# Retention scores from the turned context and a Gram matrix of the head weight, in place of projected keys

## What was changed

`context_phase` no longer projects keys. The turned context goes where the keys went and stays there through the second stage, so its buffer is no longer shared by two chunks. Ahead of the first context transposes TensorE transposes the head weight of each head (`wht`) and multiplies it by itself into `gram`, which is the head weight times its transpose; ScalarE copies both out of PSUM. The second stage projects queries with `gram` instead of the head weight and multiplies them by the turned context. The load of the remaining constants gets a semaphore of its own.

```diff
-    kt_made, v_made = m.sem("kt_made"), m.sem("v_made")
-    kt_kept, v_kept = m.sem("kt_kept"), m.sem("v_kept")
+    v_made, v_kept = m.sem("v_made"), m.sem("v_kept")
-    ct = m.stage[:, 2048:4096].rearrange("p (u c n) -> p u c n", u=2, c=DC)
-    kt = m.rows[:, 0:4096].rearrange("p (h n) -> p h n", h=RH)
+    ct = m.rows[:, 0:4096].rearrange("p (h n) -> p h n", h=RH)
+    wht = m.stage[:, 5120:5376].rearrange("p (h d) -> p h d", h=RH)
+    gram = m.stage[:, 5376:5632].rearrange("p (h d) -> p h d", h=RH)
...
                 if q >= 1:
-                    pe.wait_ge(kt_kept, 2 * q)
-                for h in range(RH):
-                    mm = pe.matmul(ktp[h][:, :], head_w[:, h], ct[:, q % 2, h], start=True, stop=True)
-                mm.then_inc(kt_made, 1)
-                if q >= 1:
                     pe.wait_ge(v_kept, 2 * q)
...
             pe.wait_ge(head_w_in, 32)
+            for h in range(RH):
+                mm = pe.transpose(gp[0][:, h * P:(h + 1) * P], head_w[:, h], ident)
+            mm.then_inc(m.wh_turned, 1)
+            pe.wait_ge(m.wht_kept, 1)
+            for h in range(RH):
+                mm = pe.matmul(gp[1][:, h * P:(h + 1) * P], wht[:, h], wht[:, h], start=True, stop=True)
+            mm.then_inc(m.gram_made, 1)
             transposes(0)
...
-                if q >= 2:
-                    act.wait_ge(v_made, q - 1)
-                act.copy(ct[:, q % 2, 0], turn[q % 2][0][:, :]).then_inc(ct_ready[q % 2], 1)
+                act.copy(ct[:, 0, q * 512:(q + 1) * 512], turn[q % 2][0][:, :]).then_inc(ct_ready[q % 2], 1)
...
-                act.wait_ge(kt_made, q + 1)
-                act.copy(kt[:, 0, q * 512:(q + 1) * 512], ktp[0][:, :]).then_inc(kt_kept, 1)
...
+            act.wait_ge(m.wh_turned, 1)
+            act.copy(wht, gp[0][:, 0:RH * P].rearrange("p (h d) -> p h d", h=RH)).then_inc(m.wht_kept, 1)
+            act.wait_ge(m.gram_made, 1)
+            act.copy(gram, gp[1][:, 0:RH * P].rearrange("p (h d) -> p h d", h=RH)).then_inc(m.gram_kept, 1)
...
-                if q >= 2:
-                    dve.wait_ge(v_made, q - 1)
-                dve.tensor_copy(ct[:, q % 2, 1], turn[q % 2][1][:, :]).then_inc(ct_ready[q % 2], 1)
+                dve.tensor_copy(ct[:, 1, q * 512:(q + 1) * 512], turn[q % 2][1][:, :]).then_inc(ct_ready[q % 2], 1)
...
-                dve.wait_ge(kt_made, q + 1)
-                dve.tensor_copy(kt[:, 1, q * 512:(q + 1) * 512], ktp[1][:, :]).then_inc(kt_kept, 1)
...
-                    mm = pe.matmul(qp[h][:, :], head_w[:, h], xt[:, q % 2, h], start=True, stop=True)
+                    mm = pe.matmul(qp[h][:, :], gram[:, h], xt[:, q % 2, h], start=True, stop=True)
...
-                        mm = pe.matmul(sp_[h][:, 0:P], qt[:, h, k * P:(k + 1) * P], kt[:, h, b * P:(b + 1) * P],
+                        mm = pe.matmul(sp_[h][:, 0:P], qt[:, h, k * P:(k + 1) * P], ct[:, h, b * P:(b + 1) * P],
```

More of the change, by code:

```diff
@@ L181, in context_phase @@
     x_in, head_w_in, w_in, late_in = m.sem("x_in"), m.sem("head_w_in"), m.sem("a_w_in"), m.sem("late_in")
-    m.head_w_in, m.a_w_in, m.late_in = head_w_in, w_in, late_in
+    m.const_in = m.sem("const_in")
+    m.a_w_in, m.late_in = w_in, late_in
     turned, ct_ready = m.sem("ctx_turned"), [m.sem(f"ct_ready{i}") for i in range(2)]
-    kt_made, v_made = m.sem("kt_made"), m.sem("v_made")
-    kt_kept, v_kept = m.sem("kt_kept"), m.sem("v_kept")
+    v_made, v_kept = m.sem("v_made"), m.sem("v_kept")
+    m.wh_turned, m.wht_kept, m.gram_made, m.gram_kept = m.sem("wh_turned"), m.sem("wht_kept"), m.sem("gram_made"), m.sem("gram_kept")
     router_zeroed = m.sem("router_zeroed")
     ctx_tiles = m.weights[:, 0:T * D].rearrange("p (q k d) -> p q k d", q=NCH, k=CH)
-    ct = m.stage[:, 2048:4096].rearrange("p (u c n) -> p u c n", u=2, c=DC)
-    kt = m.rows[:, 0:4096].rearrange("p (h n) -> p h n", h=RH)
+    ct = m.rows[:, 0:4096].rearrange("p (h n) -> p h n", h=RH)
     v = m.rows[:, 4096:8192].rearrange("p (t n) -> p t n", t=T)
+    wht = m.stage[:, 5120:5376].rearrange("p (h d) -> p h d", h=RH)
+    gram = m.stage[:, 5376:5632].rearrange("p (h d) -> p h d", h=RH)
     head_w = m.proj[:, 0:RH * P].rearrange("p (h e) -> p h e", h=RH)
@@ L194, in context_phase @@
     turn = [m.ps[0:2], m.ps[6:8]]
-    ktp, vp = m.ps[2:4], m.ps[4:6]
+    gp, vp = m.ps[2:4], m.ps[4:6]
     ctx_rows = a["ctx_2048"].rearrange("(t p) d -> p t d", p=P)
@@ L208, in _ @@
             sp.dma_start(m.x[:, T // 2:T], x_rows[:, T // 2:T]).then_inc(x_in, 16)
-            sp.dma_start(m.const[:, P:], a["const"][:, P:]).then_inc(head_w_in, 16)
+            sp.dma_start(m.const[:, P:], a["const"][:, P:]).then_inc(m.const_in, 16)
             wg_w = m.proj[:, 256:768].rearrange("p (c n) -> p c n", c=DC)
@@ L245, in products @@
                         at = (k % 2) * D + h * P
-                        mm = pe.matmul(vp[k // 2][:, at:at + P], ct[:, q % 2, h, k * P:(k + 1) * P], head_w[:, h],
+                        mm = pe.matmul(vp[k // 2][:, at:at + P], ct[:, h, (q * CH + k) * P:(q * CH + k + 1) * P], head_w[:, h],
                                        start=True, stop=True)
@@ L339, in retention_scores_phase @@
     ab = m.bias[:, 1024:1280].rearrange("p (h s) -> p h s", h=RH)
-    head_w = m.proj[:, 0:RH * P].rearrange("p (h e) -> p h e", h=RH)
     wg_w = m.proj[:, 256:768].rearrange("p (c n) -> p c n", c=DC)
@@ L389, in _ @@
             pe.wait_ge(m.a_w_in, 64)
+            pe.wait_ge(m.gram_kept, 1)
             transposes(0)
@@ L469, in _ @@
         def _(pool):
-            pool.wait_ge(m.head_w_in, 48)
+            pool.wait_ge(m.const_in, 16)
             find_rstd(m, pool, LN_RETENTION)
```

## The program it belongs to

```python
xh = x.reshape(b, s, h, hd)
kh = k.reshape(b, s, h, hd)
vh = v.reshape(b, s, h, hd)
Q = jnp.einsum('bshd,hde->bshe', xh, Wh)
K = jnp.einsum('bshd,hde->bshe', kh, Wh)
V = jnp.einsum('bshd,hde->bshe', vh, Wh)
scores = jnp.einsum('bshe,bthe->bhst', Q, K) / jnp.sqrt(jnp.float32(hd))
masked = scores * Dn[None, :, :, :]
A = jnp.maximum(jnp.abs(masked.sum(axis=0)), 1.0)
O = jnp.einsum('hst,bthe->bshe', A, V).reshape(b, s, dim)
```

## The kernel as it stood

| what | value |
|---|---|
| time, median of 3 runs | 955.14 us (952.85 to 955.19) |
| span of the profiled execution | 951.8 us |
| TensorE matmul busy | 802.0 us (84%) |
| VectorE busy | 534.9 us (56%) |
| ScalarE busy | 318.0 us (33%) |
| GpSimd busy | 329.1 us (35%) |
| mean granted clock of TensorE | 0.928 of full |
| granted clock from 20 to 26, 26 to 32, 32 to 38, 38 to 44 us | 1.00, 0.79, 0.50, 0.85 |

### Profiler output for the unedited kernel

The page is one execution under the profiler, slowest core; times in us unless marked ns, Lnnn a source line. Parts: engine busy times, 40 slices in busy tenths (PEclk is TensorE's granted clock), DMA queues, the critical chain, the costliest instruction groups (busy, mean ns, idle before and its releaser), DMA issues. The chain is left out here.

```text
span 951.8 us, 13899 instructions
## 1 busy us (share of the span) xinstructions
PE 802.0 (84%) x3856; PEld 518.1 (54%) x3857; DVE 534.9 (56%) x1198; ACT 318.0 (33%) x632; POOL 329.1 (35%) x306
## 2 busy tenths in 40 slices
PE   7797738999999996985999998546999999999920
PEld 5575534666666663453566665335566666666610
DVE  4526861222222220884778776685677777777628
ACT  3124322222222221121565565234322222222217
POOL 0256300111111110056445441102466666666420
PEclk9798977999999998997999999768999999999975
DMA  7710274000000001106300000491122222222239
GB/s 255 300 53 1 69 228 151 22 22 22 22 26 24 26 19 42 58 0 223 131 1 0 0 0 1 125 401 32 55 89 88 87 87 85 88 88 86 68 123 352
DMA packets 46077, 84.53 MB, mean 89 GB/s; under 512 B 5664, under 2 KB 31136, under 8 KB 45792
## 3 DMA queue, kind: packets, MB, share of 16 engines
q1 hardware_dynamic: 36544, 58.21, 17.2%
q0 software_dynamic: 9504, 25.96, 8.5%
HBM read 64.89 MB, written 19.27 MB: 88 GB/s over the span
## 5 line engine op out<-in xcount | busy, mean ns | idle before, releaser
L1854 PE MATMUL psum<-weights,stage 128*128 x320 | 146.1, 600 | 2.0 <-ACT stage L1907 1.7
L1048 POOL DMA_INDIRECT stage<-xn,source x99 | 97.9, 988 | 136.1 <-SPq L1787 56.8
L1120 PE MATMUL psum<-weights,stage 128*128 x304 | 139.7, 604 | 1.0 <-ACT stage L1183 1.0
L1219 DVE TENSOR_TENSOR rows<-psum,rows 128x512 f32<-128x512 f32 x38 | 26.3, 692 | 170.9 <-ACT rows L1174 170.9
L1054 POOL DMA_INDIRECT y<-bias,dest x80 | 79.7, 997 | 64.7 <-DVE bias L1820 52.5
L1799 DVE TENSOR_TENSOR stage<-psum,rows 128x512 f32<-128x512 f32 x80 | 51.6, 686 | 74.8 <-PE psum L1854 74.8
L1854 PEld LDWEIGHTS psum<-weights,stage 128*128 128x128 f32 x320 | 58.4, 193 | 61.4 <-issue 61.4
L1120 PEld LDWEIGHTS psum<-weights,stage 128*128 128x128 f32 x304 | 55.9, 194 | 58.4 <-issue 58.4
L1737 POOL TENSOR_TENSOR weights<-stage,const 128x1024 f32<-128x1024 f32 x32 | 60.2, 1901 | 57.5 <-ACT stage L1669 55.6
L1054 POOL DMA_INDIRECT y<-stage,dest x19 | 18.8, 991 | 173.5 <-ACT stage L1188 173.5
L1875 PE MATMUL psum<-weights,proj 128*128 x320 | 75.9, 380 | 2.1 <-ACT proj L1915 2.1
(11 more groups left out here) (225 smaller groups left out, 1392.3 us busy)
## 6 DMA issues: line engine op xcount, KB each, us to landing
weights<-in_L_ffn_gate_up_proj SPq DMA_DIRECT2D x16, 512.0 KB, 10.6
rows<-y SPq DMA_DIRECT2D x12, 512.0 KB, 8.7
weights<-in_L_ffn_Wg SPq DMA_DIRECT2D x4, 1024.0 KB, 11.0
weights<-in_L_ffn_Wu SPq DMA_DIRECT2D x4, 1024.0 KB, 13.0
xn<-stage SPq DMA_DIRECT2D x8, 512.0 KB, 3.2
weights<-in_L_ffn_Wd SPq DMA_DIRECT2D x4, 1024.0 KB, 9.7
weights<-in_L_ffn_down_proj SPq DMA_DIRECT2D x16, 256.0 KB, 5.6
rows<-_L_ffn_gate_up_proj_bias SPq DMA_DIRECT2D x1, 4096.0 KB, 16.0
```

Source lines behind the costliest of these rows:

```text
L1048: pool.indirect_dma_start(rows_in[:, i], None, a[f"xn{n}"], bass.IndirectOffsetOnAxis(ap=m.source[:, b:b + 1], axis=0)).then_inc(rows_in_s ...
L1120: mm = pe.matmul(ps[:, :], xt[:, c], rhs, start=(c == 0), stop=(c == DC - 1))
L1219: steps.did(dve.tensor_tensor(prod[:, u], g_ps[u][:, :], sig[:, u], ALU.mult))
L1854: mm = pe.matmul(gu[u][:, w], xt[:, u, w, c], rhs, start=(c == 0), stop=(c == DC - 1))
```

## A guess before measuring

VectorE, waiting for all of x, was taken to bound the first stage: 16.2 + 5.5 + 2.4 + 1.0 = 25.1 us instead of 28.3, so the second stage starts 3.2 to 3.5 us sooner; predicted 951.7 us, range 949.0 to 955.0.

## Measured

The kernel needs nearly the same time, 0.26% less.

| what | before | after |
|---|---|---|
| time, median of 20 runs each | 953.96 us (950.53 to 956.49) | 951.62 us (947.45 to 953.67) |
| ratio of after to before, 95% interval | | 0.9974 (0.9961 to 0.9986) |
| profiled execution: its own time | not listed | 953.05 us |
| profiled execution: span, mean granted clock | 951.8 us, 0.928 | 951.2 us, 0.916 |

The kernel is 2.34 us faster by the medians; that is 0.26%, and the interval allows 1.3 to 3.7 us (0.9986 and 0.9961 of 953.96). So the class that the prediction held likeliest, faster by over 0.3%, did not come; the change lies within 0.3%. The profiled execution of after is 1.4 us longer than the median (953.05 and 951.62 us), so its span says less than the stages in it.

A forecast was written before the change was run, and what follows sets the result against it.

The forecast's parts named there:

- faster by over 0.3%: Whole kernel: outcome class for the change's time, given a chance of 0.62; within 0.3% had 0.32, slower by over 0.3% 0.06.
- only part of the 7.5 us of matmuls could be had: First stage: statistics need all of x, landing near 16 us, so the second stage begins only 3.2 to 3.5 us sooner.
- VectorE would work from the arrival of x on without a wait: First stage, from 16.2 us: VectorE does statistics 5.5 us, copies 2.4 us and small operations 1.0 us back to back.
- The sum: End of VectorE's first stage: 16.2 + 5.5 + 2.4 + 1.0 = 25.1 us instead of 28.3.
- the new work on the head weight would be hidden: Before the first context rows: two transposes, two matmuls, two small copies cost nothing, the weight arriving over two microseconds earlier.
- TensorE's idle stretch and its half clock at the start of the second stage would stay: Before the second stage: TensorE's 6.05 us idle stays about as long, so the half clock granted afterwards stays too.
- the lead would pass to the end through stages without a fixed deadline: After the second stage's start: stages follow each other, expert weights load as much sooner, keeping the 3.2 to 3.5 us.
- a loss by the clock: Second stage: longer low clock after a lighter first stage gives back some 3 us; with 0.5 us setup exposed, about 955.5 us.

## Afterwards

### Why the prediction was right, and where its sum was off

Main cause. The kernel is 2.34 us faster because TensorE's sixteen key matmuls paced the first stage, and taking them out let the second stage begin 2.60 us earlier (28.76 instead of 31.36 us). With these matmuls alone put back, their results unused and the copies still gone, the second stage began at 31.84 us and the time was that of before: 953.31 us, ratio 1.0002 (0.9986 to 1.0017). With the key-sized copies alone put back, the second stage began 0.91 us later than with the change, not by their sum of 2.76 us, since three of the four on VectorE fell into its waits for the values; its time, 953.37 us with a ratio of 0.9993 (0.9977 to 1.0008), does not tell whether the copies' removal was worth some of the time too. So the cause is shown for the start of the second stage, and for the time by the kernel with the matmuls put back.

That an earlier start is worth time is borne out by all the kernels together. The kernel before, the changed kernel and six with a further edit to it (matmuls put back, copies put back, statistics reordered, only half of x waited for, a delay in two of them) began the second stage at 31.84, 31.36, 30.05, 29.67, 28.76, 28.07, 27.54 and 25.52 us in one profiled execution each; their ratios to before, in the same order, are 1.0002, 1, 0.9989, 0.9993, 0.9974, 0.9965, 0.9954 and 0.9960. From 31.84 to 27.54 us the time falls by about 1.1 us for each microsecond of start (0.0048 of 953 us for 4.30 us). Neighbours lie within each other's intervals, and the earliest start brought nothing more.

That only part of the 7.5 us of matmuls could be had, because the statistics need all of x and VectorE ends the stage: right. x came at 16.34 us (forecast 16.2), the sixteen statistics took 5.5 us, three copies 0.7 us each, the small operations 0.95 us. With five statistics waiting for the first half of x alone, the second stage started at 25.52 us.

That VectorE would work from the arrival of x on without a wait: this step failed. The sum gave 25.1 us for the end of its last small operation; it was 25.71 us. What was missing is a wait of 1.18 us; the sum was off by only half of that, since it counted 2.4 us of copies and three took 2.0 us, and the operations overlap a little in the trace. VectorE's order keeps TensorE standing 2.39 us ahead of the last value product, which then ran at half clock (granted clock 0.50), 3.61 us against 2.02 us for the chunk before. With the last turned copy moved ahead of the wait for x and the statistics spread 2, 11 and 3, TensorE stood 0.88 us, the product took 2.02 us, VectorE ended at 24.50 us and the time was 948.88 us, ratio to before 0.9954 (0.9939 to 0.997, against 0.9961 to 0.9986 for the change alone).

That the new work on the head weight would be hidden: right; its last matmuls start at 4.62 us and the context's transposes at 5.98 us (6.24 before). That TensorE's idle stretch and its half clock at the start of the second stage would stay: right, 5.75 us instead of 6.05, and 10.3 us at half clock in both.

That the lead would pass to the end through stages without a fixed deadline: by the medians right, 2.34 of 2.60 us. In the two profiled executions it was true only in part. There the lead was 3.23 us at the first router stage and 2.04 us at its end, where the same transposes took 1.97 instead of 1.57 us and the same products 1.08 instead of 0.64 us at half clock; 0.39 us were left at 924 us. The profiled execution of the changed kernel is 1.4 us longer than its median. The forecast named a loss by the clock, but at the start of the second stage, and none happened there. Over 20 executions the mean granted clock after is 0.9206; over 35 executions of before, from another session, it is 0.9285. The three executions after at 0.928 took 947.6 to 949.25 us, the twelve at 0.919 or less 950.75 to 953.67 us; ten of the 35 executions of before had 0.928 too, and took 951.35 to 954.59 us. At the same mean clock the change thus looks worth more than 2.34 us; three executions picked by their clock do not show it.

The gain that came is about one microsecond smaller than the one forecast (2.34 instead of 3.44 us by the medians); 0.6 us was missed in the first stage, and the remaining 0.5 us is less than the interval can tell from nothing, so that it was the clock is not shown. The time itself, 951.62 us, is within 0.1 us of the forecast of 951.7. That closeness is luck in part: before measured 953.96 us over 20 runs, where the forecast had started from 955.14, and the two differences nearly cancel. The likeliest class of the forecast, faster by over 0.3%, was missed, as the change is 0.26%.

What stays open: whether a given start of the second stage brings a given clock. Delaying the start by 2.55 us in the kernel with the first half of x cost 0.5 us by the ratios and 1.2 us by the medians, and the mean clock rose from 0.9217 to 0.9248; in the changed kernel itself the same delay moved the start by 1.29 us and cost 0.8 to 1.4 us, with a mean clock of 0.9219 against 0.9206. That the granted clock differs and that the same instructions take longer at the lower one is shown; what decides it for a program is not.

### What to carry to other kernels

Work taken off an engine is worth only what the next limit leaves: find the data that the end of the stage needs (here x, at 16.3 us), and add up from its arrival, in the engine's program order and with the waits of the engines that feed it, not only its own work. When a queue of one engine mixes work that waits for a transfer with copies that another engine needs, put the copies first; that reordering, which takes no work away, brought the ratio to before from 0.9974 to 0.9954, by intervals that just overlap. A lead of a few microseconds in an early stage should be followed through the later stages, and TensorE's granted clock read beside it, before it is booked.

### What the runs showed of the hardware

The time of one kernel varies with the clock that TensorE is granted: the changed kernel's executions range from 947.45 us to 953.67 us with mean clocks of 0.916 to 0.928, more than twice the gain of the change. That some stretches at the lower clock did not move with the program was not expected: in the profiles of before and after two of them began about 3 us earlier where the work came sooner, and ended at the same time, at 115 and 381 us. This holds for these two executions: others of their stretches moved as a whole, and in the profiles of the six other kernels the stretch that ended at 115 us here ended at about 111 to 116 us.

The Trainium skill, TensorE: Matmul & The Clock Gate, Part 1, says that one kernel shows different numbers of slow matmuls from run to run, depending on the gate's phase at the kernel's start. The traces agree that one program's slow matmuls differ: the same first stage ran its last value product in 3.61 us in the profile of the change and in 2.02 us in that of the delayed kernel, whose program is the same up to there. TensorE had stood 2.39 us ahead of it in the one and 1.82 us in the other, and no run here shows the gate's phase.
